# First field group laid between V's rows, V folded in stages, bulk loads moved behind the first list

### What does this kernel compute?

```python
e = stack([tbl_f[ids[:, f]] for f in range(26)], axis=1)
x1 = einsum('bik,bjk,hij->bhk', e, e, W1) + b1
x2 = einsum('bik,bjk,hij->bhk', x1, e, W2) + b2
z = sum(concat([x1, x2], axis=1), axis=-1)
h = relu(concat([z, dense_ctx], axis=1) @ W_top1 + b_top1)
h = relu(h @ W_top2 + b_top2)
y = h @ W_top3
```

### What does the change do?

ScalarE lays group 0 of quarter 0 in six pieces, one behind each of V's rows 18 to 23, where it laid them in one block ahead of row 16's copy. Three of the four dense rows (`dense_h1`) are copied by ScalarE between the copies of L(0)'s list-one sums, where VectorE did it ahead of the fold. The fold signals four stages, and the last field group's rows of V (16 to 25) come first in it, in the turn of the weights and in `z_of`. Quarter 1 takes seven marked tables instead of five, the two new ones first, and the turn waits for those two. The loads of the id rows of quarter 2 and of `wt1` and `wt2` wait for the first block of L(0).

```diff
@@ -26,12 +26,12 @@
 NALL = NS + NSV
-MARKED = (NALL, NS, NALL, NALL)
+MARKED = (NALL, NALL - 1, NALL, NALL)
 WARM_LOADS, WARM_LISTS = 4, 10
 NA = 125
-FETCH_AT, LAY_AT = 8, 16
+FETCH_AT, LAY_AT = 8, 18
 CLEAR = SQ * (F + 1) * NG // 2
...
@@ -250,8 +249,12 @@
         three = [w1_pairs[:, UV:UV + ROWS3], w1_pairs[:, UV + ROWS3:NCOL]]
+        ONE_ORDER = [*range(A0, F + 1, 4), *range(0, A0, 4)]
         turns = [(sources[i:i + 4], wgt, i)
-                 for sources, wgt in ((both, wgt2), (three, wgt3), (one, wgt1)) for i in range(0, len(sources), 4)]
+                 for sources, wgt, order in ((both, wgt2, range(0, HALF2, 4)), (three, wgt3, (0,)), (one, wgt1, ONE_ORDER))
+                 for i in order]
+        UNFOLDED = len(turns) - A0 // 4
@@ -260,6 +263,11 @@
         GRAM_MOVES = 1 + NA2
+        def in_order(q):
+            n = len(marked(q))
+            return [*range(NS, n), *range(NS)] if q == 1 else list(range(n))
@@ -306,6 +314,8 @@
             load_rows(1)
+            sp.wait_ge(sum1_filled, 1)
             load_rows(2)
@@ -357,9 +367,12 @@
                     pe.wait_ge(sum1_out, max(1, q - 1) * T1)
-                for j, f in enumerate(marked(q)):
+                for j in in_order(q):
                     if q == 0 and j >= 4:
                         pe.wait_ge(masked_ready, j - 3)
+                    if q == 1 and j == NS:
+                        pe.wait_ge(d_out, M1)
                     if q and 3 <= j < NS:
...
@@ -452,10 +465,12 @@
                 pe.wait_ge(ident_made, 1)
-                pe.wait_ge(d_out_late, M1 - 1)
-                pe.wait_ge(sum2_out, T2)
-                pe.wait_ge(v_folded, 2)
+                pe.wait_ge(masked_ready, until(1) + len(marked(1)) - NS)
                 for n, (sources, _, _) in enumerate(turns):
+                    if n == 0:
+                        pe.wait_ge(v_folded, 2)
+                    if n == UNFOLDED:
+                        pe.wait_ge(v_folded, 4)
                     if n >= 3:
@@ -473,10 +488,10 @@
                 pe.wait_ge(sum1_out, (q + 1) * T1)
-                for l in range(F):
-                    if q == 0 and l % 4 == 0:
-                        pe.wait_ge(turned_out, len(turns) - (F - l) // 4)
-                    mm = nc.tensor.matmul(z2_bank[:, 0:P], wgt1[:, l, :], sums1[:, l, :], start=False, stop=(l == F - 1))
+                for l in (*range(A0, F), *range(A0)):
+                    if q == 0 and l < A0 and l % 4 == 0:
+                        pe.wait_ge(turned_out, UNFOLDED + l // 4 + 1)
+                    mm = nc.tensor.matmul(z2_bank[:, 0:P], wgt1[:, l, :], sums1[:, l, :], start=False, stop=(l == A0 - 1))
                 mm.then_inc(z2_filled, 1)
@@ -585,6 +600,11 @@
+            def copy_dense(m):
+                act.wait_ge(d_filled, m + 1)
+                nc.scalar.activation(dense_h1[:, m, :], bank[4 + m][:, 0:(NQ - 1) * P], ACT.Identity,
+                                     bias=bt1[:, m:m + 1]).then_inc(d_out, 1)
             def copy_z(q):
@@ -602,7 +622,7 @@
-            def lay(q, c):
+            def lay_piece(q, c, i):
@@ -612,13 +632,18 @@
-                if c < 2:
-                    nc.scalar.activation(columns(RAW + l0), fields(slice(0, P)), ACT.Copy)
-                nc.scalar.activation(columns(LIST1[c]), fields(slice(0, P)), ACT.Square)
-                for g in range(NG):
-                    rows = slice(g * SQ, (g + 1) * SQ)
-                    last = nc.scalar.activation(diag[rows, q % 2, :, l0:l0 + n, g].rearrange("p t f b -> p f t b"),
-                                                fields(rows), ACT.Copy)
+                if i == 0:
+                    return nc.scalar.activation(columns(RAW + l0), fields(slice(0, P)), ACT.Copy)
+                if i == 1:
+                    return nc.scalar.activation(columns(LIST1[c]), fields(slice(0, P)), ACT.Square)
+                g = i - 2
+                rows = slice(g * SQ, (g + 1) * SQ)
+                return nc.scalar.activation(diag[rows, q % 2, :, l0:l0 + n, g].rearrange("p t f b -> p f t b"),
+                                            fields(rows), ACT.Copy)
+            def lay(q, c):
+                for i in range(int(c == 2), 2 + NG):
+                    last = lay_piece(q, c, i)
                 return last
@@ -656,16 +681,16 @@
                     act.wait_ge(ones_made, 1)
-                    lay(0, 0)
                 act.wait_ge(v_filled, l + 1)
                 nc.scalar.activation(at(vmat, l * NCOL, (1, NCOL)), bank[l % 4][:, 0:NCOL], ACT.Copy).then_inc(v_out, 1)
+                if LAY_AT <= l < LAY_AT + 2 + NG:
+                    lay_piece(0, 0, l - LAY_AT)
             act.wait_ge(kbias_made, 1)
             act.wait_ge(emb_turned, 2)
             lay(0, 1).then_inc(first_diag_ready, 1)
             lay_last(0)
             act.wait_ge(hot_ready, 1)
-            act.wait_ge(d_filled, 1)
-            nc.scalar.activation(dense_h1[:, 0, :], bank[4][:, 0:(NQ - 1) * P], ACT.Identity, bias=bt1[:, 0:1]).then_inc(d_out, 1)
+            copy_dense(0)
@@ -673,6 +698,8 @@
                         copy_sum1(q, n)
+                        if q == 0 and n % 2 and n < 2 * M1 - 1:
+                            copy_dense(n // 2 + 1)
                     if q:
...
@@ -815,10 +841,10 @@
                     dve.wait_ge(last_diag_ready, 1)
-                for j, f in enumerate(marked(q)):
-                    dve.wait_ge(candidates_filled, until(q) + j + 1)
+                for i, j in enumerate(in_order(q)):
+                    dve.wait_ge(candidates_filled, until(q) + i + 1)
                     nc.vector.tensor_tensor(masked[:, j], candidates(q, j).rearrange("p (b k) -> p b k", k=K),
-                                            at(mask[:, f - OF, q], 0, (1, RP), (0, K)), ALU.mult).then_inc(masked_ready, 1)
+                                            at(mask[:, SMALL[j] - OF, q], 0, (1, RP), (0, K)), ALU.mult).then_inc(masked_ready, 1)
                 dve.wait_ge(masked_ready, until(q + 1))
...
@@ -889,39 +915,48 @@
-            def fold_v(second):
+            def fold_v():
                 dve.wait_ge(v_out, F)
-                if second:
-                    dve.wait_ge(v_folded, 1)
-                def pieces(n):
+                def pieces(n, second):
                     for d, i, count, round_ in pair_pieces(n):
                         j = i + d - n if round_ else i + d
                         if not (second and d == 0):
                             yield d * n + i, count, *((i, j) if second else (j, i))
-                for o, count, l, f in pieces(NU):
-                    add(at(vmat, A0 * NCOL + o, (LIST1[1], 2), (1, count), (NCOL, NA2)),
-                        at(vmat, l * NCOL + XCOL + f, (NU * (NCOL + 1), 2), (NCOL + 1, count), (NUV, NA2)))
-                    add(at(vmat, V0 * NCOL + o, (1, count), (NCOL, NV)),
-                        at(vmat, l * NCOL + UV + f * NV, (NCOL + NV, count), (1, NV)))
-                    add(at(vmat, LIST1[1] + o, (1, count), (NCOL, NU)),
-                        at(vmat, (V0 + l) * NCOL + UV + f, (NCOL + 1, count), (NV, NU)))
-                for o, count, l, f in pieces(NA2):
-                    add(at(vmat, LIST1[2] + o, (1, count), (NCOL, NUV)),
-                        at(vmat, (A0 + l) * NCOL + XCOL + f * NUV, (NCOL + NUV, count), (1, NUV)))
-                if second:
-                    for h in range(2):
-                        a = h * HALF2
-                        last = nc.vector.tensor_tensor(
-                            two_fields[:, :, h * NU * NV:(h + 1) * NU * NV].rearrange("p i (u v) -> p i u v", v=NV),
-                            at(vmat, (A0 + a) * NCOL + UV, (NCOL, HALF2), (NV, NU), (1, NV)),
-                            at(vmat, XCOL + a * NUV + V0, (NUV, HALF2), (NCOL, NU), (1, NV)), ALU.add)
-                else:
-                    last = add(at(vmat, A0 * NCOL + UV, (NCOL, NA2), (NV, NU), (1, NV)),
-                               at(vmat, V0 * NCOL + XCOL, (NUV, NA2), (1, NU), (NCOL, NV)))
+                def last_group_rows(second):
+                    for o, count, l, f in pieces(NU, second):
+                        add(at(vmat, A0 * NCOL + o, (LIST1[1], 2), (1, count), (NCOL, NA2)),
+                            at(vmat, l * NCOL + XCOL + f, (NU * (NCOL + 1), 2), (NCOL + 1, count), (NUV, NA2)))
+                def other_rows(second):
+                    for o, count, l, f in pieces(NU, second):
+                        add(at(vmat, V0 * NCOL + o, (1, count), (NCOL, NV)),
+                            at(vmat, l * NCOL + UV + f * NV, (NCOL + NV, count), (1, NV)))
+                        add(at(vmat, LIST1[1] + o, (1, count), (NCOL, NU)),
+                            at(vmat, (V0 + l) * NCOL + UV + f, (NCOL + 1, count), (NV, NU)))
+                    for o, count, l, f in pieces(NA2, second):
+                        last = add(at(vmat, LIST1[2] + o, (1, count), (NCOL, NUV)),
```

(35 more changed lines are left out.)

### What does the profiler show before the change?

How to read it: one execution, slowest core, us unless ns; L and a number is a source line. 1 busy time by engine, 2 the same in 40 slices (tenths; PEclk the granted TensorE clock), 3 DMA queues, 4 the chain that set the end, 5 groups by cost and what they waited for, 6 DMA issues and landing times.

```text
span 144.2 us, 5295 instructions
## 1 busy us (share of the span) xinstructions
PE 135.9 (94%) x2284; PEld 117.8 (82%) x2284; DVE 94.1 (65%) x284; ACT 86.0 (60%) x185; POOL 81.2 (56%) x81
## 2 busy tenths in 40 slices
PE   5999994998899899999989999999999998999993
PEld 5866662566899689968979998799999998999991
DVE  3797995999999999879997673994875020000000
ACT  4979478579666298764369963026989226360132
POOL 4777877777888788777878777777820000000000
PEclk9999999689999999999999999999999999999999
DMA  4999763101000511611015110000410000310000
GB/s 100 305 272 324 210 228 88 18 9 16 14 13 17 113 30 40 125 24 16 14 18 122 19 27 14 14 14 18 115 28 12 0 7 5 82 36 14 7 0 1
DMA packets 10780, 9.12 MB, mean 63 GB/s; under 512 B 3238, under 2 KB 9443, under 8 KB 10756
## 3 DMA queue, kind: packets, MB, share of 16 engines
q1 hardware_dynamic: 7924, 6.65, 17.3%
q0 software_dynamic: 2400, 1.23, 5.5%
q10 hardware_dynamic: 432, 0.88, 1.9%
HBM read 6.99 MB, written 0.00 MB: 48 GB/s over the span
## 4 chain that ended last, share of the span: by engine, by line
PE 82%; ACT 6%; DVE 6%; DMA 2%; issue 2%; ACTq 0%
PE bank L449 19%; PE bank L479 16%; PE bank L372 11%; PE bank L431 8%; PE bank L397 7%; PE bank L527 4%; ACT diag L620 4%; PE bank L474 4%; PE bank L462 3%; PE bank L502 2%; DMA w_sb<-in_w 2%; PE bank L503 2%; DVE wgt L795 2%; PE bank L535 1%; PE bank L543 1%
## 5 line engine op out<-in xcount | busy, mean ns | idle before, releaser
L345 POOL DMA_INDIRECT emb<-in_tbl,idx x75 | 80.5, 1073 | 23.9 <-issue 22.6
L573 ACT ACTIVATE sums<-bank 128x432 f32<-128x432 f32 x32 | 16.8, 534 | 20.6 <-PE bank L449 20.4
L620 ACT ACTIVATE diag<-emb_t 32x256 f32<-32x256 f32 (+1 forms) x48 | 24.1, 502 | 0.4
L479 PE MATMUL bank<-sums,wgt 128*128 128x128 f32 x208 | 23.9, 275 | 0.0
L479 PEld LDWEIGHTS bank<-sums,wgt 128*128 128x128 f32 x208 | 23.5, 192 | 0.0
L397 PE MATMUL bank<-w_pairs,sums 128*128 128x352 f32 x52 | 17.8, 501 | 2.0 <-ACT v_or_prod L661 1.9
L795 DVE TENSOR_TENSOR v_or_prod<-v_or_prod 128x40 f32<-128x40 f32 (+19 forms) x71 | 18.2, 337 | 0.3
L397 PEld LDWEIGHTS bank<-w_pairs,sums 128*128 128x128 f32 x52 | 10.6, 207 | 8.6 <-ACT v_or_prod L661 2.5
L449 PE MATMUL bank<-diag,v_or_prod 128*32 128x108 f32 x512 | 15.4, 263 | 0.4 <-issue 0.4
L661 ACT ACTIVATE v_or_prod<-bank 128x352 f32<-128x352 f32 x26 | 11.6, 465 | 6.2 <-PE bank L397 4.3
L449 PE MATMUL bank<-diag,prod 128*32 128x108 f32 (+1 forms) x384 | 14.1, 262 | 1.1 <-ACT diag L620 1.1
(11 more groups left out here) (99 smaller groups left out, 190.9 us busy)
## 6 DMA issues: line engine op xcount, KB each, us to landing
sums<-sums_raw SPq DMA_DIRECT2D x8, 160.0 KB
emb<-in_tbl,idx POOLq DMA_INDIRECT x75, 2.8
wt<-in_W_top SPq DMA_DIRECT2D x2, 512.0 KB, 10.7
ids_row<-in_ids_of SPq DMA_DIRECT2D x3, 320.0 KB, 6.7
sums<-in_w_t SPq DMA_DIRECT2D x1, 640.0 KB, 7.0
gram<-sums_raw SPq DMA_DIRECT2D x40, 8.0 KB
table_sb<-in_tbl SPq DMA_DIRECT2D x4, 140.0 KB
sums<-in_w_t ACTq DMA_DIRECT2D x1, 512.0 KB
```

The lines of the kernel that those rows point to most:

```text
L345: nc.gpsimd.indirect_dma_start(out=emb[:, q, f * K:(f + 1) * K], out_offset=None, in_=tables[ORDER[f]], in_offset=bass.IndirectOffsetOnAxi ...
L479: mm = nc.tensor.matmul(z2_bank[:, 0:P], wgt1[:, l, :], sums1[:, l, :], start=False, stop=(l == F - 1))
L573: nc.scalar.activation(sums1[:, :, n * G1 * NG:(n + 1) * G1 * NG].rearrange("p l (t g) -> p l t g", g=NG), sum1_banks[n % 3][:, 0:G1 * W1] ...
L620: last = nc.scalar.activation(diag[rows, q % 2, :, l0:l0 + n, g].rearrange("p t f b -> p f t b"), fields(rows), ACT.Copy)
```

### How long did it take before?

| what | value |
|---|---|
| median of 3 runs | 147.09 us (145.05 to 148.59) |
| profiled execution | 146.02 us, its span 144.2 us |
| TensorE busy | 135.9 us (94%) |
| VectorE, ScalarE, GpSimd busy | 94.1, 86.0, 81.2 us |
| chain that ended last | PE 82%, ACT 6%, DVE 6%, DMA 2%, issue 2% |
| granted TensorE clock, 25 to 31 us | 0.72 of full speed (1.00 in the stretches beside it) |

### What did the forecast say?

TensorE's work and the fold bound the turn: lists 3.2 us sooner, tables costing 1.2, by both bounds a 1.9 us lead, kept to the end. From a level between median and profiled execution: 144.9 us, range 142.8 to 147.2.

### Faster or slower?

Change in run time: +3.6%.

The changed kernel takes 151.56 us (median of 4 runs, 150.96 to 152.5) against 147.09 us; the ratio is 1.0358, 95% interval 1.0231 to 1.0485. It is slower.

The account below looks back on a forecast made before the run.

Parts of the forecast that it names:

- lead of 1.9 us: At the turn of the weights: by both bounds, TensorE's own work and the fold's end, the turn starts 1.9 us sooner.
- The sum: Up to the turn: lists 3.2 us sooner, two tables cost 1.2, the fold bounds too; lead 1.9 us, taken as kept.
- strongest way to the other side: Beside the lists: bulk loads hold up quarter 1's gathers and second-list sum moves some 4 us; 149 us; slower 0.09.
- Laying the first group between V's rows: Before the first lists: spreading ScalarE's pieces among V's row copies starts the lists near 33.3 instead of 36.49, 3.2 us gained.
- The lists then run as before: First lists in L(0): no change in their length was counted, so their earlier start passes on in full.
- Two more tables: Behind the lists, on TensorE: cost 1.2 us at 0.59 a table, alone putting the turn 2.0 us ahead of 48.96.
- The turn waits for the whole fold: Two masked tables follow the fold on VectorE; fold ends near 46.2, two products at 0.41, turn starts near 47.0.
- TensorE keeps the lead of 1.9 us to the end: From the turn on: TensorE stays busy; in quarter 1 VectorE's longer fetch eats its earlier fold, two fewer gathers help.

### Why was the prediction wrong?

Forecast were 144.9 us, in a range of 142.8 to 147.2, by a lead of 1.9 us at the turn of the weights that TensorE then carries on. Measured were 151.56 us against 147.09.

**The step that failed: what the late bulk loads cost.** The sum gave them nothing. They stood only in its strongest way to the other side, which had them hold up the gathers of quarter 1 and the moves of the sums, at 149 us, with 0.09 for a slower kernel. The gathers did get slower, with a median of 4.9 us from issue to landing between 33 and 47 us where it was 2.6, but nothing on the path waited for them. What waited was TensorE itself: 4.24 us in the middle of list two (the hole), then 2.5 us at 0.50 of its clock.

**The main cause of the measured outcome is the one wait that moves 1.5 MB of loads (quarter 2's id rows, `wt1`, `wt2`) beside the first lists.** With that wait taken out of the changed kernel it took 146.86 us instead of 151.56 (timed apart, beside the kernel before at 146.37 and at 147.09), and the hole was gone. With that wait alone added to the kernel before, it took 152.32 us against 146.37, with a hole of 4.58 us at the same place. With the same loads issued behind the lists it took 146.76 us. The link between the loads and the hole is read from the traces, not varied by itself: between 34 and 44 us no instruction packet moved, TensorE's stand lies where its program has no wait, and it ended 2.4 to 2.6 us behind the 16 KB packet that came at 45.2 us, and 2.0 to 2.5 us behind it where the wait was added alone. That this packet held TensorE's instructions is inferred from those times, and from the counts: in the four profiles without the hole it came when TensorE was at record 214 to 224 of its program, in the two with the hole when TensorE stood behind record 348.

**The other steps.**
- Laying the first group between V's rows lets the lists start near 33.3, 3.2 us sooner: they started at 33.79, 2.70 sooner. Right in kind, a little less in size.
- The lists then run as before, for which the sum had no term: for list one wrong by 1.44 us. TensorE now stands 2.28 us ahead of them instead of 1.08, and in this profile they began at half clock. Filler products over that stand brought list one back to 6.51 us and the clock to 1.00 in all of ten runs. The fall isn't certain behind such a stand: in the profile with the loads behind the lists the clock stayed at 1.00 behind 2.34 us.
- Two more tables cost 1.2 us, at 0.59 a table: 1.29 measured in the changed kernel, behind the hole, and 1.08 at full clock with the loads behind the lists.
- The turn waits for the whole fold, which ends near 46.2: it ended at 45.19, so the fold was not what set the turn. With neither hole nor half clock (loads behind the lists) the turn started at 47.01, where 47.0 was forecast; the fold was done at 45.03 there, so TensorE's own work set it. That the hundredths agree is luck, as the lists started 0.35 us later than forecast and the tables cost less.
- TensorE keeps the lead of 1.9 us to the end: not shown. In that same profile 1.8 us at the turn were 0.8 us at the start of L(1), which waited 0.45 us for ScalarE's last group; but VectorE, which ScalarE waited for, had stood 1.95 us for the late id rows. With the loads early and more filler products, 0.6 us at the turn (48.19 against 48.80) were 0.7 us at the start of L(1). No version without the hole was measurably faster than the kernel before (ratios 1.013, 1.0146 and 1.0, the last one within 0.9949 to 1.0051).

So without its harmful part the change is at ratios of 1.0 to 1.015 and not at the forecast. With the loads early, the 2.8 us of the earlier start went to the clock (1.5) and to the two tables (1.1). Of the last 1 us of the changed kernel's longer span, added behind the turn, 0.8 came in L(1), 0.7 of it in the last 128 records of list one (4.60 us up to the next stage, 3.91 before). TensorE's weight loads stood three times there, 0.8 us together, for nothing that the profile shows; the cause stays open.

### What carries over to other kernels?

Bulk loads had a price here though no engine waited for their data: before moving such loads, look for what else needs the DMA engines in that stretch, and count the instruction packets among it. In these runs the stretch to avoid was the one where TensorE goes through many short instructions in a microsecond; 8 us later, behind the lists, the same loads opened no hole and left no difference from the kernel before that could be told. Look also for who needs the moved data: there VectorE stood 1.95 us for id rows. An earlier start is worth only what the next limit leaves of it, so follow the lead to the next stage, the clock included, before adding it to the sum.

### What did the runs show of the hardware that was not expected?

- Loads that took 0.9 to 1.0 of the DMA engines from 42 to 44 us, and about half of them on average from 34 to 44, went with no instruction packet at all in those ten us; one that was due near 39.8 us (estimated from the kernel before) came at 45.2. It was late though the share was only 0.51 from 36.5 to 41.7 us.
- In the trace such a stall is called "issue", in TensorE's products (4.24 us) and in its weight loads (4.4 us) alike, and no semaphore belongs to it.
- A stand of 2.27 to 2.34 us ahead of the lists was followed by half clock in two profiles and by full clock in a third.
